# Banks and order of the attention in a fused attention and mixture-of-experts kernel

**Trace summary.** The page is one execution under the profiler, slowest core; times in us unless marked ns, Lnnn a source line. Parts: engine busy times, 40 slices in busy tenths (PEclk is TensorE's granted clock), DMA queues, the critical chain, the costliest instruction groups (busy, mean ns, idle before and its releaser), DMA issues.

```text
span 344.9 us, 10243 instructions
## 1 busy us (share of the span) xinstructions
PE 302.0 (88%) x3808; PEld 249.7 (72%) x3808; DVE 274.6 (80%) x585; ACT 202.5 (59%) x620; POOL 177.0 (51%) x169
## 2 busy tenths in 40 slices
PE   0893779988988898899999999999999999999970
PEld 0772337656655665799999999999999986666650
DVE  5869899999999999966867768759666648888860
ACT  3842224555445655576776776767777786666430
POOL 2610007777777775055756756665566650923120
PEclk9998557999999999999999999999999999999995
DMA  7999995111111111412222221231221008932010
GB/s 214 251 166 182 185 322 155 57 48 56 50 56 55 51 56 53 114 39 67 62 68 66 80 69 56 59 83 52 72 71 51 29 27 208 294 115 64 4 48 15
DMA packets 47489, 32.48 MB, mean 94 GB/s; under 512 B 3738, under 2 KB 44221, under 8 KB 47440
## 3 DMA queue, kind: packets, MB, share of 16 engines
q1 hardware_dynamic: 43120, 23.36, 30.8%
q0 software_dynamic: 4320, 8.47, 7.5%
HBM read 16.47 MB, written 15.80 MB: 94 GB/s over the span
## 4 chain that ended last, share of the span: by engine, by line
PE 70%; DVE 19%; issue 5%; DMA 1%; ACT 1%; DVEq 0%; POOL 0%; SPq 0%; POOLq 0%
PE y_ps L545 18%; PE t_ps L536 18%; PE s_ps L446 9%; PE t_ps L477 6%; PE y_ps L495 4%; DVE sb_mx L883 4%; DVE sb_probs L887 3%; PE y_ps L501 3%; DVE sb_rsum L895 3%; PE m_ps L508 3%; PE v_ps L528 2%; DVE sb_rope_products L680 2%; PE qk_ps L390 2%; PE y_ps L412 2%; DVE sb_rope_products L676 2%
## 5 line engine op out<-in xcount | busy, mean ns | idle before, releaser
L368 POOL DMA_INDIRECT token_results<-sb_ys,sb_xs x71 | 85.8, 1208 | 63.7 <-ACT sb_ys L639 50.8
L632 ACT ACTIVATE sb_hT<-t_ps,sb_wl 128x128 f32<-128x128 f32 x284 | 81.2, 369 | 38.5 <-PE t_ps L536 37.1
L347 POOL DMA_INDIRECT slot_rows<-sb_xn,sb_pos x64 | 62.2, 972 | 51.6 <-DVE sb_late L836 31.5
L536 PE MATMUL t_ps<-sb_xsT,sb_wl 128*128 128x128 f32 x568 | 75.1, 275 | 0.0
L545 PE MATMUL y_ps<-sb_wl,sb_hT 128*128 128x128 f32 x568 | 75.1, 275 | 0.0
L914 DVE COPY sb_wl<-sb_expert_weights 128x1156 f32 x71 | 54.6, 769 | 20.8 <-issue 20.8
L545 PEld LDWEIGHTS y_ps<-sb_wl,sb_hT 128*128 128x128 f32 x568 | 69.1, 192 | 0.4 <-issue 0.4
L536 PEld LDWEIGHTS t_ps<-sb_xsT,sb_wl 128*128 128x128 f32 x568 | 69.0, 192 | 0.3
L613 ACT ACTIVATE sb_probsT<-t_ps 128x1024 f32<-128x1024 f32 x32 | 32.8, 1025 | 54.4 <-PE t_ps L477 54.1
L446 PE MATMUL s_ps<-sb_km,sb_rot 32*64 32x256 f32 x384 | 34.5, 430 | 11.9 <-DVE sb_probs L887 9.3
L883 DVE TENSOR_REDUCE sb_mx<-s_ps 128x16 f32<-128x1024 f32 x32 | 39.0, 1219 | 5.0 <-PE s_ps L446 4.8
(11 more groups left out here) (101 smaller groups left out, 365.7 us busy)
## 6 DMA issues: line engine op xcount, KB each, us to landing
slot_rows<-sb_zeros SPq DMA_DIRECT2D x1, 4680.0 KB, 32.8
sb_xs<-slot_rows SPq DMA_DIRECT2D x36, 130.0 KB, 2.3
sb_expert_weights<-in_L_ffn_w SPq DMA_DIRECT2D x1, 2048.0 KB, 36.6
sb_expert_weights<-in_L_ffn_w SPq DMA_DIRECT2D x8, 256.0 KB, 5.7
sb_xn<-token_results SPq DMA_DIRECT2D x3, 512.0 KB, 7.4
sb_expert_weights<-token_results SPq DMA_DIRECT2D x3, 512.0 KB, 7.5
out<-sb_acc SPq DMA_DIRECT2D x3, 512.0 KB, 5.0
sb_acc<-in_L_attn_x SPq DMA_DIRECT2D x3, 384.0 KB, 5.8
```

What stands on the lines that cost most here:

```text
L347: pool.indirect_dma_start(xg_dram, bass.IndirectOffsetOnAxis(ap=pos[:, k, t:t + 1], axis=0), xn[:, t, :], None).then_inc(scattered[h], 16)
L368: pool.indirect_dma_start(y_dram, bass.IndirectOffsetOnAxis(ap=xs[:, u, ICOL:ROW].bitcast(I32), axis=0), ys[:, w, :], None, bounds_check=T ...
L536: mm = pe.matmul(t_ps[:, FC * (m % 2) + f, :], wl[:, m % RING, f * P:(f + 1) * P], xsT[:, m % 2, :], start=True, stop=True)
L632: ins = act.activation(hT[:, m % 2, f, :], t_ps[:, FC * (m % 2) + f, :], ACT.Gelu, bias=wl[:, m % RING, W_B1 + f:W_B1 + f + 1])
```

**Old kernel.**

| what | value |
|---|---|
| median time | 347.39 us |
| profiled execution: its own time, and its span | 346.65 us, 344.9 us |
| TensorE / VectorE / ScalarE / GpSimd busy, share of the span | 88% / 80% / 59% / 51% |
| 60 to 100 us (attention ahead of the experts): TensorE, VectorE busy of 40.00 us | 36.62, 39.36 us |
| 160 to 200 us (experts): TensorE, VectorE busy of 40.00 us | 40.00, 29.83 us |
| 300 to 312 us (attention behind them): TensorE, VectorE busy of 12.00 us | 11.73, 10.67 us |
| last addition to `acc` on VectorE, start and duration | 336.27, 0.29 us |
| last addition on GpSimd, start and duration | 336.70, 0.72 us |

**Computes.**

```python
xn = layernorm(x)                              # x: (2, 2048, 128), 4096 tokens
# attention: 16 heads of 8, within chunks of 64 tokens
q, k, v = split(xn @ w_attn.T)
q, k = rope(q), rope(k)
p = softmax(q @ k.T / sqrt(8))                 # per chunk and head
attn = (p @ v) @ w_proj.T
# experts: top 2 of 8, F = 512
logits = xn @ gate_w + gate_b
routing = softmax over the two best logits
ffn = sum over e of routing[:, e] * (gelu(xn @ w1[e] + b1[e]) @ w2[e] + b2[e])
out = x + attn + ffn
```

**Change tried.** PSUM: `s_ps` takes four banks, one per row group, in place of two; `qk_ps` and `m_ps` go. The projections of q and k use the bank of `v_ps` (for late pairs the last bank of `s_ps`), the output product goes to `y_ps[:, 2]`, the experts' result to `y_ps[:, 3]`. The scores are issued in one go. The output product moves from the end of part 3 to part 0, behind the scores. For tiles 0 to 27 ScalarE copies the output product into the buffer of `xnT` and GpSimd adds it at the end; for the last four VectorE adds it to `acc` after GpSimd has added the expert results there. The value product of the last tile has a bank of its own.

```diff
-        qk_ps = ctx.enter_context(nc.psum_tensor("qk_ps", [P, 4, P], F32))
-        s_ps = ctx.enter_context(nc.psum_tensor("s_ps", [P, NJ * NG, CHUNK], F32))
-        m_ps = ctx.enter_context(nc.psum_tensor("m_ps", [P, 4, P], F32))
+        s_ps = ctx.enter_context(nc.psum_tensor("s_ps", [P, NG, 4 * P], F32))
+        s4_ps = s_ps[:, :, 0:NJ * CHUNK].rearrange("p g (j k) -> p g j k", j=NJ)
...
+        def values_bank(t):
+            return s_ps[:, 0, 0:2 * P].rearrange("p (a q) -> p a q", a=2) if t == TILES - 1 else y_ps[:, 0:2, :]
...
# GpSimd, the end
-            for g in range(len(GROUPS) - 1):
+            for a, g in enumerate(ADD_ORDER):
...
-                pool.wait_ge(acc_done, GROUPS[g + 1])
+                if g < FIRST_ADDED:
+                    pool.wait_ge(o_kept, GROUPS[g + 1])
+                    pool.tensor_tensor(got[1][:, ts, :], got[1][:, ts, :], kept(ts), ALU.add).then_inc(kept_added, 1)
...
# TensorE
+            def project_values(n):
+                wait_from(pe, vbd_ready, n - 2)
+                pe.wait_ge(prod_done, min((n + 2) // 2 + 1, LATE_PAIR))
...
+                pe.matmul(v_ps[:, 0, :], xnT[:, (n - 2) * P:(n - 1) * P], wv[:, :], start=True, stop=True).then_inc(v_done, 1)
...
-            def scores(m, groups):
+            def scores(m):
...
-                for g in groups:
-                    gs = slice(GRP * g, GRP * (g + 1))
-                    for c in range(2):
+                for c in range(2):
+                    for g in range(NG):
+                        gs = slice(GRP * g, GRP * (g + 1))
...
-                        mm = pe.matmul(s_ps[cs, NJ * g:NJ * (g + 1), :], rot_of(m // 2)[gs, 0, ks], km[gs, m // 2 % 2, :, ks],
+                        mm = pe.matmul(s4_ps[cs, g, :, :], rot_of(m // 2)[gs, 0, ks], km[gs, m // 2 % 2, :, ks],
...
                 if part == 0:
-                    if has(2):
...
-                        pe.matmul(v_ps[:, 0, :], xnT[:, (n - 2) * P:(n - 1) * P], wv[:, :], start=True, stop=True).then_inc(v_done, 1)
...
-                        scores(n - 1, (0, 2)).then_inc(s_half, 1)
-                if part == 1:
-                    if has(1):
-                        pe.wait_ge(s_half, n)
-                        scores(n - 1, (1, 3)).then_inc(s_done, 1)
...
+                        scores(n - 1).then_inc(s_done, 1)
+                    if has(4):
+                        pe.wait_ge(yT_ready, n - 3)
...
+                        pe.matmul(y_ps[:, 2, :], yT[:, n % 2, :], wp[:, :], start=True, stop=True).then_inc(o_done, 1)
+                if part == 1 and has(2) and values_first(n):
+                    project_values(n)
...
                     mm.then_inc(t_done, 1)
+                    if not values_first(n):
+                        project_values(n)
...
                         pe.wait_ge(vbd_ready, n - 2)
-                        wait_from(pe, yT_ready, n - 3)
...
+                        if n - 3 == TILES - 1:
+                            pe.wait_ge(sub_done, TILES)
+                        else:
+                            wait_from(pe, yT_ready, n - 3)
+                            wait_from(pe, o_kept, min(n - 3, KEPT))
+                            wait_from(pe, acc_done, n - 3 - KEPT)
...
-                    if has(4):
-                        pe.wait_ge(yT_ready, n - 3)
-                        wait_from(pe, acc_done, n - 4)
-                        pe.matmul(m_ps[:, 0, :], yT[:, n % 2, :], wp[:, :], start=True, stop=True).then_inc(o_done, 1)
...
# ScalarE
+                if part == 0 and has(4) and n - 4 < KEPT:
+                    act.wait_ge(o_done, n - 3)
+                    act.copy(kept(slice(n - 4, n - 3)), y_ps[:, 2:3, :]).then_inc(o_kept, 1)
...
# VectorE
+                    if has(4 + KEPT):
+                        dve.wait_ge(o_done, n - 3)
...
+                        dve.tensor_tensor(acc[:, n - 4:n - 3, :], acc[:, n - 4:n - 3, :], y_ps[:, 2:3, :],
+                                          ALU.add).then_inc(acc_done, 1)
...
-                    if has(4):
-                        dve.wait_ge(o_done, n - 3)
-                        dve.tensor_tensor(acc[:, n - 4:n - 3, :], acc[:, n - 4:n - 3, :], m_ps[:, 0:1, :],
-                                          ALU.add).then_inc(acc_done, 1)
...
+def values_first(n):
+    return n % 2 == 1 or n >= EXPERTS_BEHIND
...
-GROUPS = (0, 8, 16, 24, 28, 30, TILES)
+GROUPS = (0, 8, 16, 24, 28, 30, 31, TILES)
+FIRST_ADDED = 4
+KEPT = GROUPS[FIRST_ADDED]
+ADD_ORDER = (0, 1, 4, 5, 6, 2, 3)
```

More of the change, by code:

```diff
@@ L175, in build @@
         got = [xn[:, :, 0:C], wall[:, :, :].rearrange("p e w -> p (e w)")[:, 0:TILES * C].rearrange("p (t c) -> p t c", c=C)]
-        qk_ps = ctx.enter_context(nc.psum_tensor("qk_ps", [P, 4, P], F32))
-        qk2_ps = qk_ps[:, :, :].rearrange("p (s u) c -> p s (u c)", s=2)
         v_ps = ctx.enter_context(nc.psum_tensor("v_ps", [P, 4, P], F32))
-        s_ps = ctx.enter_context(nc.psum_tensor("s_ps", [P, NJ * NG, CHUNK], F32))
+        s_ps = ctx.enter_context(nc.psum_tensor("s_ps", [P, NG, 4 * P], F32))
+        s4_ps = s_ps[:, :, 0:NJ * CHUNK].rearrange("p g (j k) -> p g j k", j=NJ)
         t_ps = ctx.enter_context(nc.psum_tensor("t_ps", [P, 8, P], F32))
         y_ps = ctx.enter_context(nc.psum_tensor("y_ps", [P, 4, P], F32))
-        m_ps = ctx.enter_context(nc.psum_tensor("m_ps", [P, 4, P], F32))
         x_in = [sem(f"x_in{i}") for i in range(6)]
@@ L207, in build @@
             sem("qk_done"), sem("sines_done"), sem("prod_done"), sem("sw_done"), sem("rot_done"), sem("km_ready"))
-        s_half = sem("s_half")
         v_done, vbd_ready, s_done, max_done, sub_done = (
             sem("v_done"), sem("vbd_ready"), sem("s_done"), sem("max_done"), sem("sub_done"))
-        rsum_done = sem("rsum_done")
+        rsum_done, o_kept, kept_added = sem("rsum_done"), sem("o_kept"), sem("kept_added")
         t_done, pT_ready, y_done, yT_ready, o_done, acc_done = (
@@ L244, in wait_from, with pair_bank, result_bank, kept @@
                 eng.wait_ge(semaphore, value)
+        def values_bank(t):
+            return s_ps[:, 0, 0:2 * P].rearrange("p (a q) -> p a q", a=2) if t == TILES - 1 else y_ps[:, 0:2, :]
+        def pair_bank(pair):
+            bank = v_ps[:, :, :].rearrange("p a c -> p (a c)") if pair < LATE_PAIR else s_ps[:, NG - 1, :]
+            return bank.rearrange("p (s c) -> p s c", s=2)
+        def result_bank(m):
+            return v_ps[:, 3, :] if m == SLOT_TILES - 1 else y_ps[:, 3, :]
+        def kept(ts):
+            return xnT[:, ts.start * P:ts.stop * P].rearrange("p (t c) -> p t c", c=C)
         def rot_of(pair):
@@ L304, in _ @@
             y_t = y_dram.rearrange("(k t p) c -> k p t c", k=TOP_K, p=P)
-            for g in range(len(GROUPS) - 1):
+            for g in ADD_ORDER:
                 ts = slice(GROUPS[g], GROUPS[g + 1])
@@ L310, in _ @@
                 ts = slice(GROUPS[g], GROUPS[g + 1])
-                sp.wait_ge(tile_done, g + 1)
+                if g < FIRST_ADDED:
+                    sp.wait_ge(tile_done, ADD_ORDER.index(g) + 1)
+                else:
+                    sp.wait_ge(acc_done, GROUPS[g + 1] - KEPT)
                 sp.dma_start(out_t[:, ts, :], acc[:, ts, :]).then_inc(out_done, 16)
@@ L376, in _ @@
                 pool.tensor_tensor(got[1][:, ts, :], got[0][:, ts, :], got[1][:, ts, :], ALU.add).then_inc(part_done, 1)
-                pool.wait_ge(part_done, g + 1)
-                pool.wait_ge(acc_done, GROUPS[g + 1])
+                pool.wait_ge(part_done, a + 1)
+                if g < FIRST_ADDED:
+                    pool.wait_ge(o_kept, GROUPS[g + 1])
+                    pool.tensor_tensor(got[1][:, ts, :], got[1][:, ts, :], kept(ts), ALU.add).then_inc(kept_added, 1)
+                    pool.wait_ge(kept_added, sum(a < FIRST_ADDED for a in ADD_ORDER[:a + 1]))
                 pool.tensor_tensor(acc[:, ts, :], acc[:, ts, :], got[1][:, ts, :], ALU.add).then_inc(tile_done, 1)
@@ L386, in project @@
             def project(pair):
+                if pair < LATE_PAIR:
+                    wait_from(pe, vbd_ready, 2 * pair - 4)
                 wait_from(pe, prod_done, pair)
                 for s in range(2):
-                    mm = pe.matmul(qk2_ps[:, s, :], wqk[:, s, :], xnT[:, 2 * pair * P:2 * (pair + 1) * P], start=True, stop=True)
+                    mm = pe.matmul(pair_bank(pair)[:, s, :], wqk[:, s, :], xnT[:, 2 * pair * P:2 * (pair + 1) * P], start=True, stop=True)
                 mm.then_inc(qk_done, 1)
@@ L418, in _ @@
                     for s in range(4):
-                        pe.transpose(s_ps[:, 2 * s:2 * s + 2, :], raw[:, s, :], ident)
-                    pe.transpose(m_ps[:, 0, 0:E * FC], raw[0:E * FC, 4, :], kc[0:E * FC, K_ID:K_ID + E * FC]).then_inc(wT_done, 1)
+                        pe.transpose(s_ps[:, s, 0:P], raw[:, s, :], ident)
+                    pe.transpose(s_ps[:, 0, 2 * P:2 * P + E * FC], raw[0:E * FC, 4, :], kc[0:E * FC, K_ID:K_ID + E * FC]).then_inc(wT_done, 1)
```

(103 more changed lines are left out.)

**Effect.** Change in run time: -1.2%.

The changed kernel takes 343.12 us (median of 6 runs, 340.8 to 344.23) against 347.07 us before (median of 6, 346.18 to 347.83). The ratio is 0.9877, 95% interval 0.9835 to 0.9918: faster by 1.2%. Its profiled execution took 340.8 us, the shortest of its six runs, with a span of 339.0 us; before, 346.65 us and 344.9 us. The traces therefore account for a difference of 5.9 us, while the interval allows 2.8 to 5.7 us.

The account below looks back on a forecast made before the run. VectorE (98% busy) bounds the part ahead of the experts, TensorE the experts, a 4.13 us ring through TensorE and VectorE the tiles behind. Terms -0.5 - 0.6 + 0.5 + 1.2, about +0.6 us, give 347.9 us, range 343 to 351.

Parts of the forecast that it names:

- what GpSimd's last addition costs: At the kernel's end: GpSimd's addition goes away, 0.72 us and its two signals, 0.9 us in all.
- The scores in one phase: Behind the experts: eight score matmuls at once take 0.8 us, not 1.40; the 0.6 us saved turns into a wait.
- The prediction's own case for a faster kernel: Wait for yT shorter than in the end's rows, so the scores' gain comes through: 342 us; chance of faster 0.32.
- Its case for a slower one: TensorE restarts slowly after each wait, 0.3 us in each of twelve tiles: 351 us; chance of slower 0.25.
- The ring behind the experts: Behind the experts: yT wait 1.44 us plus TensorE work 2.69 us makes 4.13 us; 0.5 us more over a dozen tiles.
- Ahead of the experts and at their border: VectorE loses its addition, 0.03 us per tile, 0.5 us over sixteen; the first tile behind the experts keeps 0.6 us.
- The last tiles: At the end: value products of tiles 30 and 31 each follow the output before them, 2.1 us later.

**Why the prediction was wrong.**

The prediction was 347.9 us, no real change, range 343 to 351. The kernel took 343.12 us, at the fast edge of that range, and was faster than before by more than the runs scatter (ratio 0.9877, 95% interval 0.9835 to 0.9918).

**The main cause, and the step that failed: what GpSimd's last addition costs.** The prediction put it at the addition's 0.72 us and two signals, 0.9 in all. Taking GpSimd off the end was worth 6.4 us in the traces: from the end of VectorE's last addition to the end of the span, 8.34 us before and 1.98 us after. At the end of the program every engine has a drain, an instruction that stands until the engine has finished what it was given. GpSimd's lasts until 7.2 us behind its last instruction, and the program ends when it does. Before, the last instruction was the addition at 336.70 us, so that the drain held the end until 344.6 us although the last store had landed and SyncE had drained by 339.5 us. In the changed kernel GpSimd's last instruction is at 322.8 us, and the drain is hidden. Two runs show that this is the cause. The kernel before with only this end changed took 341.41 us (ratio 0.9819), no slower than the full change. The changed kernel with one 0.10 us fill on GpSimd behind the last addition took 347.66 us (ratio 1.0014), all of the gain lost.

I had read the last 7.5 us of the span before, which follow GpSimd's addition, as the landing of the last store; the prediction does not mention them and so carried them over unchanged. The trace offered the check: its list of transfers has 2.3 us from issue to landing for the two stores of 128 KB, and the last of them was issued at 337.45 us. The Trainium skill, page "VectorE: DVE Perf Modes", section "The DRAIN you can't avoid", puts the DRAINs that the preamble and postamble bring at about 12 ns on all five engines. Whether the drains at the end of this program are of that kind is not shown. SyncE's took 7 ns, but VectorE's 324 ns and GpSimd's 7,313 to 7,945 ns when it ended last; the measurement decides.

**The scores in one phase: the mechanism was right.** The prediction said that the eight score matmuls, issued at once and not in two phases of four, would take about 0.8 us in place of 1.40, and that the gain would turn into a wait for yT, the value product divided by its sum, because the output product now stands ahead of the values projection. They take 0.69 us, and TensorE then idles 0.79 us for yT. The Trainium skill, page "TensorEngine Tiling (Array Packing)", section "Gotcha 1: PSUM Pressure", says that different row tiles cannot use one PSUM bank at the same time; the two phases on two banks at 1.40 us and the one phase on four at 0.69 us are in line with that, but no run issues row groups that share a bank at once. With the scores put back into two phases the kernel took 344.47 us (0.9911), and its step was 4.09 us against 4.01: one phase brings 0.08 us per step. With the output product put back behind the value product, behind the experts only, it took 334.47 us (0.9624) at 3.58 us per step. So with the output product in its old place the step went from 4.10 us (two phases, the kernel before) to 3.58 us (one phase), and with it in its new place only from 4.09 to 4.01 us: the new place is what eats the scores' gain. (The two kernels with the old place also differ in banks and in VectorE's addition; in the first of them TensorE, busy 11.73 of 12.00 us, sets the pace.) The prediction's own case for a faster kernel, 342 us by that gain coming through, is close to the measured time by accident; the gain did not come through. Its case for a slower one, a slow restart of TensorE after each wait, is not seen either: behind the wait of 0.79 us the output product took 0.49 us, as in the kernel before, and the granted clock from 300 to 312 us was 1.00 in both.

**The ring behind the experts was sized 0.12 us too long.** The ring is the closed chain of value product, reciprocal, yT, output product, values projection, transposes and next value product. It was forecast at 1.44 + 2.69 = 4.13 us, half a microsecond lost over a dozen tiles; it measured 4.01 us, and ten steps gained 0.84 us over the 4.10 us of before. The 1.44 us from the reciprocal's start to TensorE's next start came from the rows at the end of the kernel before; in the ring they are 1.34 us. Between reciprocal and yT, where the kernel before has VectorE's addition, lie only 0.02 us of the difference; the rest lies between yT's end and TensorE's start, 0.14 against 0.04 us, and why is open. This moves the sum by 1.3 us.

**Ahead of the experts and at their border** the forecast was 0.5 us gained by the addition that VectorE loses (0.03 us per tile), and 0.6 us in the first step behind them. The first reciprocal behind them comes 0.84 us sooner, but 0.50 us of this is there at tile 0 already, before a single addition has been saved, and the reciprocal of tile 0 starts anywhere from 55.3 to 57.4 us over the six profiled kernels. Distances between reciprocals are steadier. From tile 2 to tile 16 they are 68.74 and 68.79 us in the two profiled kernels that keep the addition and 68.52 to 68.55 us in the four without it: 0.2 us, about 0.015 us per tile, half of the forecast. From the last reciprocal ahead of the experts to the first behind them it is 142.90 us before and 143.03 us after, so that the 0.6 us is not seen.

**The last tiles.** The forecast was 2.1 us more for the value products of tiles 30 and 31, each behind the output before it. From the reciprocal of tile 28 to that of tile 31 it is 9.27 us before and 11.38 us after, 2.11 us more. The size was right, by some luck: the two steps that the forecast names grew by 1.42 and 0.33 us, and the other 0.36 us lie between the reciprocals of tiles 28 and 29, which it does not name.

In all, the forecast sum was +0.6 us (with 347.39 us that makes 348.0, where the prediction has 347.9). With 6.4 us in place of 0.9 for GpSimd's end it would have been -4.9 us, inside the measured interval. The traces give 0.84 us up to the first reciprocal behind the experts, 0.84 us over ten steps, 2.14 us lost from there to VectorE's last addition and 6.4 us gained behind it, 5.9 us in all for the pair that was profiled. The timed runs show less, 3.95 us between the medians; the profiled execution of the changed kernel was the fastest of six.

**What to carry to other kernels.**

Look at what stands between the last useful instruction and the end of the span, engine by engine, before you call it the store's landing: a drain can hold the program open long after the data is out. In these runs it was GpSimd's, 7.2 us; let it finish early, and give the last work to an engine whose drain is short (VectorE's took 0.32 us). When you shorten a phase, follow the ring it belongs to: an instruction moved in behind it can need a result that was just produced, and then the freed time comes back as a wait. Here the shorter score phase was worth 0.08 us per step with the output product in its new place (kernels at 344.47 and 343.12 us) and 0.52 us with it in its old one, where the kernel took 334.47 us.

**What the runs showed of the hardware.**

- GpSimd's drain at the end of the program ended 7.2 us behind its last instruction in all six profiled kernels: 7.2 us behind an addition of 128x256, one of 128x512 and a fill of 128x1 alike. Of the other engines, ScalarE's took 1.06 us beside its last activation of 1.02 us, VectorE's 0.32 us beside an addition of 0.29 us, SyncE's 7 ns. Why GpSimd needs this long is open; nothing in the traces shows what it does in that time.
- Eight score matmuls of 32 rows by 64 columns, each row group with its own bank, took 0.69 us for all, against 1.40 us in two phases of four.
- Transposes that follow a full-size matmul take 0.87 us of the chain, those that follow the small score matmuls 1.02 us, for the same eight instructions. The timeline, which counts their overlap with the matmul ahead of them, has 1.04 and 1.09 us.
